# Attention output: the residual sum one turn earlier on VectorE, and another order of TensorE's work

### Which function is being tuned?

```python
block_out = Sq * (Sq * jax.nn.sigmoid(Sq))
out_t = jnp.einsum('bn,bnd->bd', sm, block_out)
y = jnp.transpose(cell_out, (1, 0, 2)) @ W_out.T
...
h = h + _L0_attn_ref(_layernorm(h, axis=-1), ...)
h = h + _L0_ffn_ref(_layernorm(h, axis=-1), ...)
# _L0_ffn_ref begins with
pooled = x.mean(axis=1)
gate = jax.nn.softmax(pooled @ gate_w.T, axis=-1)
```

### What does the change do?

VectorE's residual sum of a group becomes a function of its own. The first group's is still done at the start of its turn; each later one is done in the turn before, between the aggregation of the statistics and the reciprocal. In TensorE's turn the time sum is now that of two groups back and stands behind the fold, then comes the product, and the transposes of the group before come last. After the last turn the time sum still owed is made ahead of the last transposes. ScalarE's and GpSimd's orders stay as they are.

```diff
                 def _(dve):
-                    def turn(g, u, first, last):
+                    def residual_sum(g, u):
                         hg = H[:, ds(g * NT, NT), :].rearrange("p (q k) d -> p q k d", k=2)
                         dve.wait_ge(y_ps, g + 1)
                         nc.vector.tensor_tensor(hg, hg, ps[:, 2 + 2 * u:4 + 2 * u, :].rearrange(
                             "p k (q d) -> p q k d", d=D), ALU.add).then_inc(h2_ready, 1)
+
+                    def turn(g, u, first, last):
+                        if first:
+                            residual_sum(g, u)
                         dve.wait_ge(h2_ready, g + 1)
...
                         for j in range(NT):
                             ins = nc.vector.bn_aggr(mv[:, j, :], stats[:, j, :])
                         ins.then_inc(mv2, 1)
+                        if not last:
+                            residual_sum(g + 1, 1 - u)
                         dve.wait_ge(std2, g + 1)
                         nc.vector.reciprocal(rstd[:], std[:]).then_inc(rstd2, 1)
...
                     def turn(g, u, first, last):
                         if not last:
                             fold_in(g + 1, 1 - u, False)
-                        if not first:
-                            transposes(g - 1, 1 - u)
+                        if g >= 2:
+                            time_sum(u, g == 2, False)
                         if not last:
                             product(g + 1, 1 - u, first)
                         if not first:
-
-                            time_sum(1 - u, isinstance(g, int) and g == 1, False)
+                            transposes(g - 1, 1 - u)
 
                     pe.wait_ge(wout_in, 16)
                     fold_in(0, 0, True)
                     product(0, 0, True)
                     groups(pe, turn)
+                    time_sum(NG % 2, False, False)
                     transposes(NG - 1, (NG - 1) % 2)
                     time_sum((NG - 1) % 2, False, True)
```

### What does the profiler show before the change?

How to read it: one execution, slowest core, us unless ns; L and a number is a source line. 1 busy time by engine, 2 the same in 40 slices (tenths; PEclk the granted TensorE clock), 3 DMA queues, 4 the chain that set the end, 5 groups by cost and what they waited for, 6 DMA issues and landing times. The chain is left out here.

```text
span 1698.9 us, 37971 instructions
## 1 busy us (share of the span) xinstructions
PE 1466.0 (86%) x13128; PEld 1005.9 (59%) x13273; DVE 1417.3 (83%) x2265; ACT 829.4 (49%) x1482; POOL 1169.8 (69%) x834
## 2 busy tenths in 40 slices
PE   7999999838888888888888888888888888499895
PEld 5666767425555555555555555555555555367794
DVE  4777776558999999999999999998999999488785
ACT  1454545414444444444444444443444444267688
POOL 6553550017888888888888888887888888565450
PEclk9999999968999999999999999998999999699898
DMA  3243232346466546555654655564465562342007
GB/s 130 69 103 112 84 114 83 111 110 116 103 119 119 102 114 118 102 113 116 127 99 116 121 97 110 114 129 94 102 118 107 113 121 64 111 108 63 2 2 223
DMA packets 194854, 177.52 MB, mean 104 GB/s; under 512 B 76252, under 2 KB 179798, under 8 KB 185066
## 3 DMA queue, kind: packets, MB, share of 16 engines
q1 hardware_dynamic: 186618, 171.81, 45.6%
q10 hardware_dynamic: 2928, 2.25, 0.7%
q0 software_dynamic: 5120, 1.05, 0.6%
HBM read 138.76 MB, written 48.73 MB: 110 GB/s over the span
## 5 line engine op out<-in xcount | busy, mean ns | idle before, releaser
L834 POOL TENSOR_TENSOR keep<-S,route 128x1024 f32<-128x1024 f32 x286 | 561.7, 1964 | 0.0
L933 PE MATMUL ps<-delta,KV 16*128 16x128 f32 x4608 | 415.0, 296 | 80.3 <-ACT ps L861 63.7
L831 POOL TENSOR_TENSOR decayed<-S,brep 128x512 f32<-128x512 f32 x286 | 370.8, 1297 | 160.7 <-DVE S L1003 145.1
L933 PEld LDWEIGHTS ps<-delta,KV 16*128 16x128 f32 x4608 | 312.7, 187 | 271.5 <-issue 197.5
L865 ACT ACTIVATE ps<-ps 128x512 f32<-128x512 f32 x288 | 167.6, 582 | 471.0 <-PE ps L933 467.8
L1003 DVE TENSOR_TENSOR S<-ps,keep 128x1024 f32<-128x1024 f32 x288 | 352.6, 1224 | 26.8 <-DVE ps L997 0.5
L997 DVE TENSOR_TENSOR ps<-ps,route 128x1024 f32<-128x1024 f32 x288 | 352.1, 1223 | 1.6 <-ACT ps L867 1.5
L861 ACT ACTIVATE ps<-decayed 128x512 f32<-128x512 f32 x288 | 173.3, 602 | 126.3 <-POOL decayed L831 99.0
L904 PE MATMUL ps<-S,held 128*32 128x128 f32 x4640 | 202.2, 292 | 35.1 <-DVE S L1003 11.9
L987 DVE TENSOR_TENSOR ps<-ps,S 128x512 f32<-128x512 f32 x288 | 202.4, 703 | 15.3 <-remote 5.3
L335 POOL DMA_INDIRECT xcat<-emb_dram,rel_g x128 | 129.2, 1009 | 115.6 <-DVE xcat L363 75.8
(11 more groups left out here) (182 smaller groups left out, 1698.6 us busy)
## 6 DMA issues: line engine op xcount, KB each, us to landing
brep<-beta_dram SPq DMA_DIRECT2D x280, 256.0 KB, 4.8
kvb_dram<-opb SPq DMA_DIRECT2D x144, 96.0 KB
route<-route_dram SPq DMA_DIRECT2D x72, 128.0 KB, 2.7
out_dram<-held SPq DMA_DIRECT2D x36, 256.0 KB, 3.9
parts_dram<-wtok_sb SPq DMA_DIRECT2D x18, 384.0 KB, 5.0
keyT_dram<-kT SPq DMA_DIRECT2D x18, 256.0 KB, 2.5
KV<-kvb_dram SPq DMA_DIRECT2D x288, 16.0 KB
KV<-kvb_dram SPq DMA_DIRECT2D x36, 128.0 KB
```

The costliest lines, as they stand in the source:

```text
L831: nc.gpsimd.tensor_tensor(decayed[:, X], S[:, at(1, X)], brep[:, (r // 2) % 2, r % 2, X * UNIT:(X + 1) * UNIT], ALU.mult).then_inc(decayed ...
L834: nc.gpsimd.tensor_tensor(grouped(keep[:, of_half(X)]), grouped(S[:, of_half(X)]), weight(r, 1, X), ALU.mult).then_inc(keep_ready, 1)
L933: mm = nc.tensor.matmul(ARG[a][X][:, u * P:(u + 1) * P], KV[32 * c:32 * c + 16, r // TG, r % TG, 2 * X + m, :], delta[32 * c:32 * c + 16, ...
```

### How long did it take before?

| what | value |
|---|---|
| time, median of 3 runs | 1698.64 us (1698.49 to 1700.46) |
| profiled execution, its own time | 1701.05 us |
| its span in the trace | 1698.9 us |
| granted TensorE clock, mean over the span | 0.965 |
| busy: PE / DVE / ACT / POOL | 1466.0 / 1417.3 / 829.4 / 1169.8 us |
| residual sums of the stage (18) | first start 1478.3, last start 1570.0 us |

### Faster or slower?

Run time went up by 2.7%.

The changed kernel takes 1745.33 us (median of 4, 1742.04 to 1746.89) against 1698.57 us: a ratio of 1.027, 95% interval 1.0257 to 1.0283, 46.8 us more. The profiled execution took 1745.74 us and its span is 1743.6 us, 44.7 us more than the span before; the granted clock over the span is 0.962 (0.965 before).

What follows compares the result with a forecast made beforehand. A loop closed by ScalarE's order, now including copy of z and product, bounds the stage: 15 turns at about 7.4 us, two at about 5.0, 2.3 more before, about 123 us against 91.7; 31 us more, 1730 us, range 1720 to 1742.

Steps and rivals of the forecast that it cites:

- The direction and the loop: Eighteen-group stage: slower, chance 0.93; copy of z and product enter the loop, normalising pair's start to transposes 3.5 to 3.6 us.
- the time sum and the early residual sum lie in the slack: TensorE's time sum and VectorE's residual sum, in their new places, were claimed not to lengthen the turn.
- The size of a turn: Each turn of the stage grows by 2.2 to 2.4 us, to 7.3 to 7.5 us.
- its upper end: Top of the range, 1742 us: allows for a lower granted clock where TensorE waits some 2 us per turn.
- The terms at the two ends: Stage's ends: two turns without a product at about 5.0 us, and 2.3 us more before the first.
- the late start: Before the stage's first interval: 2.3 us more.
- The early turns of the kernel before: 17 intervals averaged 5.39 us, early ones longer for other reasons, which the longer loop was expected to hide.
- The other side: If ScalarE's order does not close the loop, turns fall to TensorE's work, some 4.9 us: 1694 us; chance of faster 0.04.

### Why the forecast of a slower kernel was right and its size too small

**The direction and the loop: right.** The main cause of the slower kernel (1745.33 us after 1698.57, ratio 1.027, 1.0257 to 1.0283) is that TensorE makes the product before the transposes while ScalarE still copies z out only behind its normalising pair. Copy and product, which used to run beside the chain from one transposes to the next, became links of it. TensorE's new order alone took 1739.59 us, and the stage's 17 turns from the first transposes to the last 132.71 us, where the changed kernel has 132.64 and the kernel before 90.82; VectorE's early sum alone took 1706.37 us; both together with the copy of z moved ahead of the normalising pair 1705.55 us. The forecast named this loop link by link, and from the start of the pair to the transposes it put 3.5 to 3.6 us: at full clock the trace has 3.45 us (pair at 1535.50, transposes at 1538.95).

**That the time sum and the early residual sum lie in the slack: right for this kernel.** In the changed kernel the reciprocal waits 1.65 us for the square root, behind the sum, and TensorE 2.57 us for the copy of z, behind the time sum. It is slack that the longer loop itself made: with TensorE's old order the early sum waits 1.57 us for the product, holds up the reciprocal and makes turns of 5.56 us.

**The size of a turn: this step failed.** The forecast put 7.3 to 7.5 us for each turn with a product, and 31 us in all (1730 us, at most 1742); the kernel took 1745.33, 46.8 more than before. The 15 turns with a product took 123.29 us, 8.22 each, 12.3 us more than at 7.4. The loop by itself is shorter than forecast, 6.93 us, and two effects are added to it, one that the forecast held only in part and one that it left out of its sum:

- GpSimd beside the shift. The forecast took over the 5.15 us of one turn before, in which the shift took 0.60 us; its own forecast of 7.3 to 7.5 us thus held part of this wait already. In 12 of the 15 longer turns the same GpSimd operation runs when the shift comes, and the shift takes 0.85 to 0.97 us: a full-clock turn of 7.75 us. With GpSimd's making of z held until the shift is made the shift took 0.16 us, the turn 6.93 and the kernel 1726.22.
- TensorE's clock. TensorE waits 2.57 us per turn, and in every other turn of the first nine, and in the tenth, the granted clock falls to 0.50 within the product (1.2 instead of 2.4 GHz); it is back at 1.00 in the turn after. The product then takes about 3 us instead of 1.99, the transposes behind it up to 1.9 instead of 1.04, and both are links of the loop. The forecast had the clock only as a reason for its upper end. With the wait filled by four extra matmuls the clock was 1.00 and the kernel took 1731.22 us, 14.1 us less; some 10 of these lie in the 17 turns (122.40 instead of 132.64 us). The Trainium skill, "TensorE: Matmul & The Clock Gate", section "HAM oscillation — how this bites in real kernels", tells of a matmul loop whose waits bring the clock down again in every single turn; here it fell in every other one.

The sum for the span's 44.7 us, by rows: the loop, 15 turns of 6.93 and two of 4.66 and 4.69, makes 113.3 us (113.25 measured with GpSimd held back); less 90.82 before, that is 22.5. The first transposes are 3.0 us later (1487.55 after 1484.56). They start 3.52 us after the product ahead of them (1484.03), at a granted clock of 0.52, where it is 1.83 at full clock (1537.12 to 1538.95): some 1.7 of the 3.0 is clock, the rest the loop. In 12 turns the shift holds up the loop, at 7.75 less 6.93 us 9.8 in all. What is left of the 132.64 us, 9.5, is put down to the clock in the loop; the filled wait, which shortened the 17 turns by 10.2 us, about 0.5 of it at the shift, agrees. Together 44.8. So about half of the loss is the loop, and the other half is what the loop's waits and its new phase brought with them.

**The terms at the two ends.** The two turns without a product were put at about 5.0 us and took 4.66 and 4.69; the late start at 2.3 us and was 3.0. The early turns of the kernel before, expected to be hidden, are: with GpSimd held back the first turns take 6.93 us like all others.

**The other side** (turns of some 4.9 us by TensorE's own work, 1694 us) did not come, since the loop closed. With the copy of z moved the turns are 5.4 to 6.0 us, still not 4.9, and 7 us stay over the kernel before.

What stays open: why the clock fell in every other turn and, from 1581.51 on, in none, with the same wait of 2.57 us (turns of 7.75 and 7.73 us). With TensorE's new order alone there were two such turns as well (7.74 and 7.73 us), after which it fell again; in both traces they came right behind a turn in which the wait had been only 1.37 or 1.35 us. And with GpSimd held back the clock stays up with waits of 1.76 us; that this comes from the shorter wait alone was not separated.

### What carries over to other kernels?

When one engine's order is changed, follow each result that moves earlier or later through the orders of the engines that make and use it: here a single copy, left behind two other operations on a third engine, put the product into the loop, and moving that one copy gave back 39.8 of 46.8 us. A term for a longer turn isn't only the sum of its links: look at what runs at the same time in the new phase (GpSimd beside a short VectorE operation) and at how long TensorE stands idle, since here a slower clock lengthened just TensorE's links of the loop, the product among them. Such a wait can be worth filling: four matmuls per turn whose results are overwritten shortened the 17 turns of the stage by 10.2 us.

### What did the runs show of the hardware?

- A VectorE operation of 128x4 elements took 0.16 us with GpSimd idle and 0.96 us beside a GpSimd operation on SBUF, and ended when that one ended (1543.20 and 1543.19). The Trainium skill, "SBUF — State Buffer", section "Who interferes with whom", says that a VectorE instruction with two inputs in SBUF and a GpSimd instruction that reads SBUF exclude each other; the trace agrees, for the shift reads both mean and reciprocal from SBUF.
- In a loop of 7.75 us at full clock, waits of 2.57 us went with a fall of the granted clock to 0.50 in every other of nine turns, but not in two later turns; in one of 6.93 us with waits of 1.76 us it stayed at 1.00.
